# Layernorm of the first stage: per-token scaling moved from a token-major to a channel-major tile

## The chip, the cores and the metric

One core of a Trainium2 chip runs the whole kernel as one program. The metric is the device time of one execution in microseconds (us), median of three: 2240.97 us (2240.26 to 2244.55). In the profile PE is TensorE's matmuls and PEld its weight loads, DVE is VectorE, ACT ScalarE, POOL GpSimd, SP the engine that issues DMAs.

## The reference

The model has four blocks on 2048 tokens of 1024 values; each adds a layernorm of its output to x. The change touches only the first, an SConv network of width 128 and depth 4:

```python
def layernorm(x, w, b):
    mu = jnp.mean(x, axis=-1, keepdims=True)
    var = jnp.mean((x - mu) ** 2, axis=-1, keepdims=True)
    return (x - mu) * jax.lax.rsqrt(var + EPS) * w + b
...
h = jnp.einsum('blv,dv->bld', x, Win) + bin
def body(h, p):
    y = jax.nn.silu(layernorm(h, l1w, l1b))
    y = sconv(y, pr + 1j * pi, lr + 1j * li)
    h = h + y * scl
    y = layernorm(h, l2w, l2b)
    y = jax.nn.silu(jnp.einsum('bld,fd->blf', y, w1) + b1_)
    y = jnp.einsum('blf,df->bld', y, w2) + b2_
    return (h + y, None)
h = layernorm(h, lnl_w, lnl_b)
return jnp.einsum('bld,vd->blv', h, Wout) + bout
```

The other blocks are a low-rank gated feed-forward layer, causal attention with 32 heads, and a linear layer with mixed low-rank experts.

## The kernel before

The program has four stages, A to D, one for each block; every engine runs its part of each in turn. Stage A keeps `h` in SBUF channel-major: 128 channels on the partitions, 2048 tokens as columns. The tokens are cut into four groups q = 0 to 3 of 512 columns. Groups 0 and 1 are the two halves of one sequence, 2 and 3 of the other; the scan of an odd group starts from the end of the even one. Each group goes through four layers (layernorm i = 2l, convolution by two scans, layernorm i = 2l + 1, MLP) and a last layernorm (i = 8): nine layernorms a group, 36 in all. Each group has two PSUM banks, `B0` and `B0 + 1`, and its own working tiles `sq`, `cs`, `a1`, `SA`, `SB`, `y`.

A layernorm is a chain of steps on several engines, and each signals the next by a semaphore:

- `center` (PE, L633): four fp32 matmuls with 128 columns of `h` as weights and the centering matrix as the moving operand. They subtract the mean and turn the tile at once: the result in bank B0 has tokens on the partitions, 4 x 128 columns of channels.
- `keep` (ACT, L727): four squares with a running sum into `vs`, one for each 128 tokens.
- `eps` (DVE, L886): divide by 128 and add epsilon, on 4 columns. `power` (POOL, L941): to the power of -0.5.
- `scale` (DVE, L889): bank B0 times the token's factor, into `cs`.
- `turn` (PE, L639): four transposes of `cs` into bank B0 + 1, channel-major again.
- `affine` (ACT, L735): weight, bias and Silu or identity, from bank B0 + 1 into `y`.

After it come, in even layernorms, `inputs` (DVE, L895), `inputq` (POOL, L947), the two scans (L907, L908), `convp` and `conv` on DVE (L911 to L917) and `convq` on POOL (L952). In odd ones come four `up` matmuls (L648) with their activations `hid` (ACT, L739), the `down` product (L654) and `add` (DVE, L921). After the last layernorm come output products (`out`, L602 and L603), statistics on DVE (L163, L164) and the adding of x on POOL (L183).

`plan()` orders every queue of stage A: it holds a table of steps with an engine, a cost and what they come after, and lists them greedily, the step with the longest way to the end first. The engines then run their list strictly in that order, each step behind its own semaphore wait. The table also holds the first steps of stage B (names with `b_`), such as the split of its weights (`b_w13l`, L1315), so that they may fill gaps. The stage D line L2593, fp32 matmuls of one column, is not touched and serves as a reference for duration.

Of the kernel before, what the change touches and what calls it, by code (L numbers as in the profile page):

```python
# [235 lines left out]
class StageA:  # L236


    def __init__(self, k, x_src, x_dst, xn_dst):
# [35 lines left out]
        for i in range(4):  # L275
# [3 lines left out]
         self.rinv, self.rpow, self.rho, self.tabu, self.tab, self.center, self.keep, self.eps, self.inputq, self.convq, self.power,  # L279
         self.turn, self.scale, self.affine, self.scans, self.conv, self.up, self.silu, self.down, self.add,  # L280
         self.bias, self.omm) = k.sigs(
            "a_", "winh winl var rs nm xn tr xh xl wmm h0 rinv rpow rho tabu tab center keep eps inputq convq power turn "
# [32 lines left out]
    def plan(self):  # L315
# [8 lines left out]
        def ln(q, i, *after):  # L324
            add("pe", 1.1, ("center", q, i), *after)
            add("act", 1.2, ("keep", q, i), ("center", q, i))
            add("dve", .2, ("eps", q, i), ("keep", q, i))
            add("pool", 1.2, ("power", q, i), ("eps", q, i))
            add("dve", .75, ("scale", q, i), ("power", q, i))
            add("pe", .5, ("turn", q, i), ("scale", q, i))  # L330
            add("act", .8, ("affine", q, i), ("turn", q, i))
            return "affine", q, i
# [287 lines left out]
    def pe_step(self, e, name, q, i):  # L620
# [3 lines left out]
        if name == "center":  # L624
            if i % 2:
                e.wait_ge(*self.conv(nth["conv", q, i // 2]))
            elif i:
                e.wait_ge(*self.add(nth["add", q, i // 2 - 1]))
            else:
                e.wait_ge(*self.h0(2 * q + 2))  # L630
            for t in range(4):
                o = 512 * B0 + 128 * t
                m = e.matmul(k.PS[:, o:o + 128], hc[:, 128 * t:128 * t + 128], k.cmat, start=True, stop=True)  # L633
            m.then_inc(self.center.s, 1)
        elif name == "turn":
            e.wait_ge(*self.scale(nth["scale", q, i]))
            for t in range(4):
                o = 512 * (B0 + 1) + 128 * t
                m = e.transpose(k.PS[:, o:o + 128], W["cs"][:, 128 * t:128 * t + 128], k.ident)  # L639
            m.then_inc(self.turn.s, 1)  # L640
# [79 lines left out]
    def act_step(self, e, own, name, q, i):  # L720
        k, W, nth = self.k, self.W[q], self.nth
        B0 = 2 * q
        if name == "keep":
            e.wait_ge(*self.center(nth["center", q, i]))
            for t in range(4):
                c = slice(128 * t, 128 * t + 128)
                m = e.activation(W["sq"][:, c], k.bank(B0)[:, c], ACT.Square, accum_out=self.vs[:, q, t:t + 1])  # L727
            m.then_inc(self.keep.s, 1)
        elif name == "affine":
            e.wait_ge(*self.turn(nth["turn", q, i]))  # L730
# [2182 lines left out]
```

## Time and profile before

| | us |
|---|---|
| median of 3 runs | 2240.97 |
| the profiled execution, its time | 2240.26 |
| its span, first to last instruction | 2238.6 |
| first, last start of an affine | 63.6, 313.4 |
| TensorE busy, 130 to 314 us | 162.79 of 184 |
| VectorE busy, 130 to 314 us | 139.24 of 184 |
| mean granted TensorE clock, share of full | 0.974 |

The span is what the views divide; the execution's time has 1.7 us around it. Busy time is the union of an engine's instructions. An fp32 matmul is recorded twice, a transpose once, and the ends of matmuls are modelled: the step from one start to the next tells what TensorE is occupied for, not a record's length. "[idle before <-releaser]" behind a row is the idle time before it and what ended it.

### The profile page before, as it was taken

Reading aid. Unit: us, or ns where it says so; the run is one execution under the profiler, and the core shown is the slowest. Engines: PE = TensorE matmul, PEld = TensorE weight load, DVE = VectorE, ACT = ScalarE, POOL = GpSimd, SP = SyncE. Lnnn points to the kernel's source line nnn. Section 1 sums busy time; section 2 is a strip of 40 time slices with the busy share of each in tenths; the row PEclk is TensorE's granted clock in tenths of the full one; section 3 lists DMA queues with packets and bytes.
Section 4 is the critical chain, followed back from the end, with each engine's and each line's share of the span. In section 5 each row is a group of like instructions: output and inputs, shape, how many; then the busy total and the mean of one; then the engine's idle time right before and its main releaser. Section 6 shows DMA issues by size and latency. Waiting matters only on the chain.

```text
span 2238.6 us, 30651 instructions
## 1 busy us (share of the span) xinstructions
PE 2070.0 (92%) x10504; PEld 1468.4 (66%) x10504; DVE 1435.0 (64%) x3291; ACT 919.3 (41%) x1891; POOL 1000.0 (45%) x866
## 2 busy tenths in 40 slices
PE   5788977999999989989999999899998999999998
PEld 4545436888888879755556556465543787676687
DVE  8986789666667663477675776577679555444333
ACT  5755664223333333145554555455556232221111
POOL 1344677444444420038765677578763231210000
PEclk9999998999999999999999999999988999999999
DMA  5211275122222157412224632222223673343332
GB/s 181 94 81 51 93 237 204 38 76 76 76 76 76 66 188 262 105 41 61 78 66 126 176 81 72 75 76 60 67 73 105 209 239 132 132 174 109 113 114 93
DMA packets 139595, 249.25 MB, mean 111 GB/s; under 512 B 26910, under 2 KB 69790, under 8 KB 139216
## 3 DMA queue, kind: packets, MB, share of 16 engines
q1 hardware_dynamic: 128432, 227.37, 32.0%
q10 hardware_dynamic: 11008, 19.93, 2.8%
q8 instruction: 84, 1.38, 0.3%
q14 instruction: 71, 0.58, 0.1%
HBM read 139.48 MB, written 76.02 MB: 96 GB/s over the span
## 4 chain that ended last, share of the span: by engine, by line
PE 59%; POOL 13%; DVE 9%; issue 3%; ACT 2%; DMA 1%; SPq 1%; ACTq 1%; POOLq 0%; DVEq 0%
POOL c_S L2405 8%; PE PS L2574 5%; PE PS L2578 5%; PE PS L2575 5%; PE PS L2617 5%; PE PS L1113 3%; PE PS L1114 3%; PE PS L1115 3%; PE PS L1973 3%; PE PS L1988 3%; PE PS L1955 3%; PE PS L1146 2%; PE PS L1147 2%; PE PS L1148 2%; DVE PS L2297 2%
## 5 line engine op out<-in xcount | busy, mean ns | idle before, releaser
L2142 ACT ACTIVATE c_P<-PS 128x512 f32<-128x512 f32 (+3 forms) x768 | 357.6, 494 | 322.8 <-PE PS L1973 304.0
L1955 PE MATMUL PS<-c_K,c_Q 96*128 96x512 f32 (+3 forms) x768 | 278.0, 372 | 23.2 <-DVE cst L2297 14.6
L1973 PE MATMUL PS<-c_Q,c_K 97*128 97x512 f32 (+3 forms) x768 | 282.3, 381 | 7.8 <-DMA c_Q<-c_mT 5.0
L2405 POOL TENSOR_TENSOR c_S<-c_S,c_P 128x2048 f32<-128x2048 f32 (+3 forms) x94 | 272.5, 2899 | 8.5
L1973 PEld LDWEIGHTS PS<-c_Q,c_K 97*128 97x128 f32 x768 | 147.6, 194 | 175.5 <-ACT c_P L2142 97.9
L2293 DVE TENSOR_REDUCE cst<-PS 128x1 f32<-128x512 f32 x256 | 176.0, 687 | 90.9 <-PE PS L1955 90.2
L1955 PEld LDWEIGHTS PS<-c_K,c_Q 96*128 96x128 f32 x768 | 151.0, 197 | 79.7 <-DVE cst L2297 38.7
L1988 PE MATMUL PS<-c_P,c_V 128*32 128x512 f32 (+3 forms) x1536 | 168.7, 512 | 14.1 <-ACT c_P L2142 9.6
L2297 DVE CUSTOM_DVE_ANT_0 PS<-PS,maskw,cst 128x128 f32<-128x128 f32 (+3 forms) x256 | 142.9, 558 | 59.6 <-PE PS L1955 43.4
L199 POOL TENSOR_TENSOR maskw<-maskw,mhalf 128x1 f32<-128x1 f32 x64 | 38.0, 593 | 317.5 <-DVE maskw L168 317.2
L2297 DVE CUSTOM_DVE_ANT_0 PS<-PS,maskw 128x128 f32<-128x128 f32 (+3 forms) x256 | 126.5, 504 | 65.4 <-PE PS L1955 63.3
L1246 ACT ACTIVATE b_g<-PS 128x460 f32<-128x460 f32 x96 | 53.1, 554 | 270.7 <-PE PS L1120 269.8
L1358 DVE SCALAR_TENSOR_TENSOR b_pr<-b_g,b_a 128x460 f32<-128x460 f32 x192 | 157.4, 856 | 1.6
L1456 POOL TENSOR_TENSOR b_gp<-b_g 128x230 f32<-128x230 f32 x96 | 83.6, 871 | 165.4 <-DVE b_g L1343 165.2
L2384 POOL TENSOR_SCALAR_AFFINE_SELECT c_P<-c_P 128x512 f32<-128x512 f32 x128 | 86.2, 673 | 153.8 <-ACT c_P L2142 153.8
L1113 PE MATMUL PS<-b_w13h,b_xsh 128*128 128x460 f32 (+1 forms) x384 | 148.0, 385 | 7.1 <-DVE b_xsl L1331 7.0
L2574 PE MATMUL PS<-c_xth,d_xh 128*128 128x512 f32 x384 | 154.0, 401 | 0.0
L2575 PE MATMUL PS<-c_xtl,d_xh 128*128 128x512 f32 x384 | 149.6, 390 | 0.0
L1114 PE MATMUL PS<-b_w13l,b_xsh 128*128 128x460 f32 (+1 forms) x384 | 143.8, 374 | 0.0
L1115 PE MATMUL PS<-b_w13h,b_xsl 128*128 128x460 f32 (+1 forms) x384 | 142.9, 372 | 0.0
L1931 PE MATMUL PS<-c_xth,c_wh 128*128 128x512 f32 x304 | 125.7, 414 | 5.2 <-POOL c_wl L2226 2.3
L1343 DVE TENSOR_TENSOR b_g<-b_g,PS 128x460 f32<-128x460 f32 x96 | 60.4, 629 | 103.7 <-ACT b_g L1246 103.7
(291 smaller groups left out, 4862.4 us busy)
## 6 DMA issues: line engine op xcount, KB each, us to landing
a_xin<-in_x SPq DMA_DIRECT2D x32, 512.0 KB, 4.2
d_x<-scr SPq DMA_DIRECT2D x32, 512.0 KB, 4.4
c_Q<-c_qh SPq DMA_DIRECT2D x240, 64.0 KB, 2.0
scr<-a_xin SPq DMA_DIRECT2D x16, 512.0 KB, 6.2
b_xn<-scr SPq DMA_DIRECT2D x16, 512.0 KB, 5.5
b_x<-scr SPq DMA_DIRECT2D x16, 512.0 KB, 4.7
scr<-b_x SPq DMA_DIRECT2D x16, 512.0 KB, 2.6
scr<-b_y SPq DMA_DIRECT2D x16, 512.0 KB, 3.0
```

The source lines that it names most:

```text
L1113: e.matmul(o, self.xsh[:, par, i, :], wh[:, v, i, :], start=i == 0, stop=False)
L1114: e.matmul(o, self.xsh[:, par, i, :], wl[:, v, i, :], start=False, stop=False)
L1115: e.matmul(o, self.xsl[:, par, i, :], wh[:, v, i, :], start=False, stop=False)
L1955: e.matmul(bank[:, 0:hi - lo], self.Q4[0:96, 4 * (o % 3) + g, 128 * t:128 * t + 128], self.K4[0:96, HEADS[o % 8], lo:hi], start=True, stop ...
L1973: e.matmul(self.k.bank(i % 3)[:, 0:hi - lo], self.K4[0:97, HEADS[o % 8], 128 * kt:128 * kt + 128], self.Q4[0:97, 4 * (o % 3) + g, lo:hi], ...
L1988: m = e.matmul(k.bank(5)[32 * g:32 * g + 32, lo - 512 * half:512], self.V[:, kt, o // 8, HEADS[o % 8], :], P[:, g, 0:hi - lo], start=kt == ...
L2142: e.activation(self.P[:, R % 3, g, 0:hi - lo], self.k.bank(i % 3)[:, 0:hi - lo], ACT.Exp, scale=SCALE).then_inc(self.exp_s.s, 1)
L2293: e.tensor_reduce(m, r, AX, ALU.max).then_inc(self.mx_s.s, 1)
L2297: e.tensor_tensor_reduce(out=r, in0=r, in1=self.maskw[:, 512 - n:512], scale=1.0, scalar=m if lo > 0 else -3.0e38, op0=ADD, op1=ALU.max, a ...
L2405: e.tensor_tensor(S[:, :, 512 - n:512], S[:, :, 512 - n:512], P[:, :, 0:n], ADD).then_inc(self.psum_s.s, 1)
L2574: e.matmul(o, h, wh[:, c, cols], start=c == 0, stop=False)
L2575: e.matmul(o, h, wl[:, c, cols], start=False, stop=False)
```

## The change

The layernorm stays channel-major. `center` is now one fp32 matmul with the centering matrix as weights and 512 columns of `h` moving. `keep` is a single square of the bank into `sq`; a new step `kept` (ACT) copies the centered tile into `cs`. A new step `lvar` (PE) multiplies `sq`, 128 tokens at a time as weights, with a column of 1/128: the result in bank B0 + 1 is the variance, tokens on the partitions, 4 columns. `eps` adds epsilon from there, `power` is as before. `spread` (PE) takes the place of `turn`: four fp32 matmuls whose weights are one column of factors broadcast to 128 and whose moving operand is the identity, so that each token's factor stands on all partitions of bank B0 + 1. `scale` multiplies `cs` by that bank in place, after `kept`, and `affine` reads `cs`. The table of the planner gets these steps with new costs.

```diff
@@ -322,13 +322,15 @@
             steps[key] = engine, cost, [a for a in after if a]
 
         def ln(q, i, *after):
-            add("pe", 1.1, ("center", q, i), *after)
-            add("act", 1.2, ("keep", q, i), ("center", q, i))
-            add("dve", .2, ("eps", q, i), ("keep", q, i))
-            add("pool", 1.2, ("power", q, i), ("eps", q, i))
-            add("dve", .75, ("scale", q, i), ("power", q, i))
-            add("pe", .5, ("turn", q, i), ("scale", q, i))
-            add("act", .8, ("affine", q, i), ("turn", q, i))
+            add("pe", .86, ("center", q, i), *after)
+            add("act", .65, ("keep", q, i), ("center", q, i))
+            add("act", .65, ("kept", q, i), ("center", q, i))
+            add("pe", .9, ("lvar", q, i), ("keep", q, i))
+            add("dve", .2, ("eps", q, i), ("lvar", q, i))
+            add("pool", 1.0, ("power", q, i), ("eps", q, i))
+            add("pe", .9, ("spread", q, i), ("power", q, i))
+            add("dve", .75, ("scale", q, i), ("spread", q, i), ("kept", q, i))
+            add("act", .8, ("affine", q, i), ("scale", q, i))
             return "affine", q, i
 
         for t in range(NT):
@@ -628,16 +630,20 @@
                 e.wait_ge(*self.add(nth["add", q, i // 2 - 1]))
             else:
                 e.wait_ge(*self.h0(2 * q + 2))
+            e.matmul(k.bank(B0), k.cmat, hc, start=True, stop=True).then_inc(self.center.s, 1)
+        elif name == "lvar":
+            e.wait_ge(*self.keep(nth["keep", q, i]))
             for t in range(4):
-                o = 512 * B0 + 128 * t
-                m = e.matmul(k.PS[:, o:o + 128], hc[:, 128 * t:128 * t + 128], k.cmat, start=True, stop=True)
-            m.then_inc(self.center.s, 1)
-        elif name == "turn":
-            e.wait_ge(*self.scale(nth["scale", q, i]))
+                m = e.matmul(k.PS[:, 512 * B0 + 512 + t:512 * B0 + 513 + t], W["sq"][:, 128 * t:128 * t + 128], k.onediv,
+                             start=True, stop=True)
+            m.then_inc(self.lvar.s, 1)
+        elif name == "spread":
+            e.wait_ge(*self.power(nth["power", q, i]))
             for t in range(4):
                 o = 512 * (B0 + 1) + 128 * t
-                m = e.transpose(k.PS[:, o:o + 128], W["cs"][:, 128 * t:128 * t + 128], k.ident)
-            m.then_inc(self.turn.s, 1)
+                m = e.matmul(k.PS[:, o:o + 128], self.vs[:, q, 4 + t:5 + t].broadcast_to([128, 128]), k.ident,
+                             start=True, stop=True)
+            m.then_inc(self.spread.s, 1)
         elif name == "up":
             l, m = i // 4, i % 4
             if m == 0:
@@ -722,17 +728,17 @@
         B0 = 2 * q
         if name == "keep":
             e.wait_ge(*self.center(nth["center", q, i]))
-            for t in range(4):
-                c = slice(128 * t, 128 * t + 128)
-                m = e.activation(W["sq"][:, c], k.bank(B0)[:, c], ACT.Square, accum_out=self.vs[:, q, t:t + 1])
-            m.then_inc(self.keep.s, 1)
+            e.activation(W["sq"][:, :], k.bank(B0), ACT.Square).then_inc(self.keep.s, 1)
+        elif name == "kept":
+            e.wait_ge(*self.center(nth["center", q, i]))
+            e.copy(W["cs"][:, :], k.bank(B0)).then_inc(self.kept.s, 1)
         elif name == "affine":
-            e.wait_ge(*self.turn(nth["turn", q, i]))
+            e.wait_ge(*self.scale(nth["scale", q, i]))
             l = i // 2
             w, b, f = ((self.V("lnlw"), self.V("lnlb"), ACT.Identity) if i == 8 else
                        (self.V("ln2w", l), self.V("ln2b", l), ACT.Identity) if i % 2 else
                        (self.V("ln1w", l), self.V("ln1b", l), ACT.Silu))
-            e.activation(W["y"][:, :], k.bank(B0 + 1), f, scale=w, bias=b).then_inc(self.affine.s, 1)
+            e.activation(W["y"][:, :], W["cs"][:, :], f, scale=w, bias=b).then_inc(self.affine.s, 1)
         elif name == "hid":
             m = i % 4
             e.wait_ge(*self.up(nth["up", q, i]))
@@ -882,13 +888,12 @@
         hc = self.h[:, 512 * q:512 * q + 512]
         ts = slice(512 * (q % 2), 512 * (q % 2) + 512)
         if name == "eps":
-            e.wait_ge(*self.keep(nth["keep", q, i]))
-            e.tensor_scalar(self.vs[:, q, 0:4], self.vs[:, q, 0:4], 1.0 / 128, EPS, MUL, ADD).then_inc(self.eps.s, 1)
+            e.wait_ge(*self.lvar(nth["lvar", q, i]))
+            e.tensor_scalar(self.vs[:, q, 0:4], k.bank(B0 + 1)[:, 0:4], EPS, None, ADD).then_inc(self.eps.s, 1)
         elif name == "scale":
-            e.wait_ge(*self.power(nth["power", q, i]))
-            e.tensor_tensor(W["cs"][:, :].rearrange("p (t n) -> p t n", t=4), k.bank(B0).rearrange("p (t n) -> p t n", t=4),
-                            self.vs[:, q, 4:8].rearrange("p (t o) -> p t o", o=1).broadcast_to([128, 4, 128]), MUL
-                            ).then_inc(self.scale.s, 1)
+            e.wait_ge(*self.spread(nth["spread", q, i]))
+            e.wait_ge(*self.kept(nth["kept", q, i]))
+            e.tensor_tensor(W["cs"][:, :], W["cs"][:, :], k.bank(B0 + 1), MUL).then_inc(self.scale.s, 1)
         elif name == "inputs":
             e.wait_ge(*self.affine(nth["affine", q, 2 * i]))
             e.wait_ge(*self.tab(self.tabs[9, i] if q % 2 else 11))
```

The planner's new table reorders stage A's queues. TensorE before the change, in the middle of the layers (names end in their group's number; L633 is center, L639 turn, L648 up):

```order
L648 MATMUL PS<-a_y2,a_w1 128x512 [waits s_a_ldrest,s_a_affine]
L648 MATMUL PS<-a_y2,a_w1 128x512
L639 MATMUL PS<-cst,a_cs1 128x128 [waits s_a_scale]
L639 MATMUL PS<-cst,a_cs1 128x128 x3
L648 MATMUL PS<-a_y2,a_w1 128x512 [waits s_a_silu]
L639 MATMUL PS<-cst,a_cs3 128x128 [waits s_a_scale]
L639 MATMUL PS<-cst,a_cs3 128x128 x3
L648 MATMUL PS<-a_y2,a_w1 128x512 [waits s_a_silu]
L639 MATMUL PS<-cst,a_cs0 128x128 [waits s_a_scale]
L639 MATMUL PS<-cst,a_cs0 128x128 x3
L648 MATMUL PS<-a_y3,a_w1 128x512 [waits s_a_ldrest,s_a_affine]
L648 MATMUL PS<-a_y3,a_w1 128x512
```

The same part of the layers on TensorE after it (L633 is center, L637 lvar, L644 spread, L654 up):

```order
L633 MATMUL PS<-a_h,cst 128x512 [waits s_a_conv]
L644 MATMUL PS<-cst,a_vs 128x128 [waits s_a_power]
L644 MATMUL PS<-cst,a_vs 128x128 x3
L654 MATMUL PS<-a_y2,a_w1 128x512
L637 MATMUL PS<-cst,a_sq3 128x1 [waits s_a_keep]
L637 MATMUL PS<-cst,a_sq3 128x1 x3
L644 MATMUL PS<-cst,a_vs 128x128 [waits s_a_power]
L644 MATMUL PS<-cst,a_vs 128x128 x3
L654 MATMUL PS<-a_y0,a_w1 128x512 [waits s_a_ldrest,s_a_affine]
L654 MATMUL PS<-a_y0,a_w1 128x512
L644 MATMUL PS<-cst,a_vs 128x128 [waits s_a_power]
L644 MATMUL PS<-cst,a_vs 128x128 x3
```

Three turns behind the wait for `scale` are replaced by three spreads behind the wait for `power`, and an lvar behind the wait for `keep` stands among them. The up products of group 2 are spread further apart.

ScalarE before the change, at about the same place (L727 is keep, L735 affine, L739 hid):

```order
L735 ACTIVATE a_y0<-PS,a_vec 128x512 [waits s_a_turn]
L739 ACTIVATE a_hid3<-PS,a_vec 128x512 [waits s_a_up] x4
L727 ACTIVATE a_sq2,a_vs<-PS 128x128 [waits s_a_center]
L727 ACTIVATE a_sq2,a_vs<-PS 128x128 x3
L727 ACTIVATE a_sq1,a_vs<-PS 128x128 [waits s_a_center]
L727 ACTIVATE a_sq1,a_vs<-PS 128x128 x3
L727 ACTIVATE a_sq3,a_vs<-PS 128x128 [waits s_a_center]
L727 ACTIVATE a_sq3,a_vs<-PS 128x128 x3
L735 ACTIVATE a_y2<-PS,a_vec 128x512 [waits s_a_turn]
L727 ACTIVATE a_sq0,a_vs<-PS 128x128 [waits s_a_center]
```

ScalarE after it (L731 is keep, L734 kept, L741 affine, L745 hid):

```order
L741 ACTIVATE a_y1<-a_cs1,a_vec 128x512 [waits s_a_scale]
L745 ACTIVATE a_hid0<-PS,a_vec 128x512 [waits s_a_up] x2
L741 ACTIVATE a_y3<-a_cs3,a_vec 128x512 [waits s_a_scale]
L745 ACTIVATE a_hid0<-PS,a_vec 128x512 [waits s_a_up]
L745 ACTIVATE a_hid2<-PS,a_vec 128x512 [waits s_a_up] x2
L745 ACTIVATE a_hid3<-PS,a_vec 128x512 [waits s_a_up] x2
L731 ACTIVATE a_sq0<-PS 128x512 [waits s_a_center]
L734 COPY a_cs0<-PS 128x512 [waits s_a_center]
L745 ACTIVATE a_hid3<-PS,a_vec 128x512 [waits s_a_up] x2
L731 ACTIVATE a_sq2<-PS 128x512 [waits s_a_center]
L734 COPY a_cs2<-PS 128x512 [waits s_a_center]
L741 ACTIVATE a_y0<-a_cs0,a_vec 128x512 [waits s_a_scale]
```

Each keep of four instructions has become one, with a copy behind it in this piece.

## Rows read from the trace of the kernel before

**Rows 1.** the page's engine totals, whole span.

```profile
PE 2070.0 (92%) x10504; PEld 1468.4 (66%) x10504; DVE 1435.0 (64%) x3291; ACT 919.3 (41%) x1891; POOL 1000.0 (45%) x866
```

**Rows 2.** busy us by engine in four stretches; columns in the first line.

```profile
core 0: us, PE busy (x) PEld busy (x) DVE busy (x) ACT busy (x) POOL busy (x), PEclk, DMA share, GB/s
0.00:41.00 41.00, 17.63 (x96) 15.84 (x96) 33.48 (x146) 17.36 (x21) 6.67 (x13) 1.00 0.64 197
41.00:130.00 89.00, 69.01 (x400) 51.16 (x397) 80.34 (x140) 59.54 (x149) 32.08 (x28) 0.96 0.38 133
130.00:314.00 184.00, 162.79 (x589) 88.39 (x588) 139.24 (x230) 107.75 (x308) 107.76 (x83) 0.96 0.24 79
314.00:350.00 36.00, 23.09 (x99) 15.58 (x100) 34.16 (x66) 23.58 (x27) 24.94 (x22) 0.86 0.82 284
```

**Rows 3.** waits 130 to 314: who for whom, us, times, longest us.

```profile
DVE a_vs L886 <- ACT a_sq L727: 16.4, 13, 2.9
DVE a_h L921 <- PE PS L654: 6.2, 7, 1.5
PE PS L639 <- DVE a_cs L889: 9.5, 9, 2.7
```

**Rows 4.** instruction groups 130 to 314: count, busy us, mean ns, idle before.

```profile
L941 POOL TENSOR_TENSOR a_vs<-a_vs,mhalf 128x4 f32<-128x4 f32 x26 | 26.9, 1036 | 27.8 <-DVE a_vs L886 27.0
L889 DVE TENSOR_TENSOR a_cs<-PS,a_vs 128x512 f32<-128x512 f32 x26 | 17.7, 684 | 4.7 <-POOL a_vs L941 4.4
L886 DVE TENSOR_SCALAR a_vs<-a_vs 128x4 f32<-128x4 f32 x26 | 8.4, 330 | 16.4 <-ACT a_sq L727 16.4
```

**Rows 5.** every affine: min/median/max ns, first and last start.

```profile
L735 ACT ACTIVATE a_y<-PS,a_vec x36: 767/777/865, 63.6 to 313.4; 128x512 f32<-128x512 f32 x36
```

**Rows 6.** in time (start, us, engine): center and keep of one layernorm.

```profile
145.00 0.97 PEld L633 LDWEIGHTS PS<-cst,a_h 128*128 128x128 f32 x8 [3.06 <-DVE a_h L921]
145.00 1.16 PE L633 MATMUL PS<-cst,a_h 128*128 128x128 f32 x8 [2.23 <-DVE a_h L921]
146.19 0.28 ACT L727 ACTIVATE a_sq<-PS 128x128 f32<-128x128 f32 x1 [2.70 <-PE PS L633]
147.12 0.22 ACT L727 ACTIVATION_READ_ACCUMULATOR a_sq<-PS 128x1 f32 x1
```

**Rows 7.** in time: scale, turn and affine of another layernorm.

```profile
154.19 0.69 DVE L889 TENSOR_TENSOR a_cs<-PS,a_vs 128x512 f32<-128x512 f32 x1
154.93 0.42 PEld L639 LDWEIGHTS PS<-cst,a_cs 128*128 128x128 f32 x4 [0.78 <-DVE a_cs L889]
154.93 0.66 PE L639 MATMUL PS<-cst,a_cs 128*128 128x128 f32 x4 [0.54 <-DVE a_cs L889]
155.63 0.78 ACT L735 ACTIVATE a_y<-PS,a_vec 128x512 f32<-128x512 f32 x1 [0.42 <-PE PS L639]
```

**Rows 8.** weight loads in time: two of the 512-column matmuls in a row.

```profile
161.38 0.19 PEld L654 LDWEIGHTS PS<-a_hid,a_w 128*128 128x128 f32 x1 [0.24 <-issue]
161.81 0.19 PEld L654 LDWEIGHTS PS<-a_hid,a_w 128*128 128x128 f32 x1 [0.24 <-issue]
```

**Rows 9.** one-column fp32 matmuls in the last stage.

```profile
1845.99 1.98 PEld L2593 LDWEIGHTS PS<-cst,d_acc 128*128 128x128 f32 x16
L2593 PE MATMUL PS<-cst,d_acc x32: 164/250/250, 1846.2 to 2000.9; 128*128 128x1 f32 x32
```

**Rows 10.** ScalarE and VectorE operations nearest to the added ones.

```profile
L1216 ACT COPY b_xT<-PS x32: 569/583/608, 330.2 to 760.6; 128x512 f32<-128x512 f32 x32
L739 ACT ACTIVATE a_hid<-PS,a_vec 128x512 f32<-128x512 f32 x52 | 35.5, 691 | 25.2 <-PE PS L648 24.9
L921 DVE SCALAR_TENSOR_TENSOR a_h<-PS,a_vec,a_h 128x512 f32<-128x512 f32 x13 | 9.7, 747 | 6.4 <-PE PS L654 6.2
L712 ACT ACTIVATE a_tmp<-a_tables,a_sm 128x512 f32<-128x512 f32 x3 | 2.3, 751 | 2.7 <-DVE a_tables L867 2.7
```

**Rows 11.** instruction group 60 to 330: a VectorE preparation of the next stage.

```profile
L1315 DVE TENSOR_TENSOR b_w13l<-b_w,b_w13h 128x920 fp32r<-128x920 f32 x1 | 3.2, 3162 | 0.0
```

More of the change, by code:

```diff
@@ L278, in __init__ @@
         (self.winh, self.winl, self.var, self.rs, self.nm, self.xn, self.tr, self.xh, self.xl, self.wmm, self.h0,
-         self.rinv, self.rpow, self.rho, self.tabu, self.tab, self.center, self.keep, self.eps, self.inputq, self.convq, self.power,
-         self.turn, self.scale, self.affine, self.scans, self.conv, self.up, self.silu, self.down, self.add,
+         self.rinv, self.rpow, self.rho, self.tabu, self.tab, self.center, self.keep, self.kept, self.lvar, self.eps, self.inputq, self.convq, self.power,
+         self.spread, self.scale, self.affine, self.scans, self.conv, self.up, self.silu, self.down, self.add,
          self.bias, self.omm) = k.sigs(
-            "a_", "winh winl var rs nm xn tr xh xl wmm h0 rinv rpow rho tabu tab center keep eps inputq convq power turn "
+            "a_", "winh winl var rs nm xn tr xh xl wmm h0 rinv rpow rho tabu tab center keep kept lvar eps inputq convq power spread "
             "scale affine scans conv up silu down add bias omm")
```

## Prediction

> **What bounds the kernel now.** I read the page's totals first: TensorE is busy 92% of the span, VectorE 64%, GpSimd 45%, ScalarE 41% [rows 1]. That is an average over four stages, and the change touches only the first, so I then cut that stage into stretches [rows 2]. The layernorms run from 41 us to the last affine at 313.4 us [rows 5]; what comes after 350 us is the same work as before, only earlier or later. So the question is by how much the end of the layernorm chains moves.
>
> The stretches show two regimes. From 41 to 130 us VectorE is busy 80.3 of 89 us (90%) and TensorE 69.0 (78%): the sine tables, the first statistics and the low halves of the input fill VectorE, which is the bound. From 130 to 314 us it turns round: TensorE is busy 162.8 of 184 us (88.5%), idle for 21.2, VectorE 139.2 (76%), ScalarE and GpSimd 108 each (59%) [rows 2]. The waits say why VectorE is not full there: 16.4 us until the squares are kept and 6.2 us for the MLP's down product. TensorE in turn waits 9.5 us for the scaled tile ahead of the turn [rows 3]. So in the second regime four token groups share TensorE, and it is the nearest to a bound, but a part of its idle time belongs to the layernorm's chain of hops.
>
> Of the 36 layernorms, 26 have their power and scale in 130 to 314 us [rows 4], so 10 lie in the first regime.
>
> **The change part by part, TensorE.** The old center is 8 records (4 fp32 matmuls of 128 columns, each recorded twice) and its weight loads take 0.97 us together [rows 6]. The new one is a single matmul of 512 columns, 2 records; such records follow each other by 161.81 - 161.38 = 0.43 us [rows 8], so 0.86 us. The old turn is 4 records in 0.42 us [rows 7]. It goes; spread takes its place, 4 ordinary fp32 matmuls of 128 columns, the very shape of the old center: 0.97 us. New is lvar, 4 fp32 matmuls of one column. The last stage has just that form: 16 records in 1.98 us, 0.124 us each although each has one column, since each still loads 128 x 128 weights [rows 9]; 8 of them are 0.99 us. Sum before 0.97 + 0.42 = 1.39 us, after 0.86 + 0.99 + 0.97 = 2.82 us: 1.43 us more of TensorE for each layernorm. Bounds for lvar: nothing at all, if its loads went beside other matmuls, and 1.19 us, if each took as long as the old center with its way to ScalarE (145.00 to 146.19). I take 0.99, the row of the same form. Spread has a broadcast column as its weights, which no row shows; I bound it by the turn's 0.42 and twice the center's, 1.94, and take 0.97.
>
> The Trainium skill (TensorE: Matmul & The Clock Gate, Back-to-back issue gap) gives an isolated matmul of 1 to 64 columns some 60 cycles or a 25 ns floor, which would put lvar's 8 records at about 0.2 us. The 0.124 us a record [rows 9] speaks against using that here. The same page's Terms call the transpose mode four times faster for fp32; the old turn against the old center, 0.105 against 0.121 us a record with half the records [rows 6, 7], shows a factor of 2.3.
>
> **ScalarE.** Keep was 4 squares with their sums, from 146.19 to the last readout's end at 147.12 + 0.22 = 147.34: 1.15 us [rows 6]. Now it is one square over 512 columns and one copy. A copy of this shape from PSUM has a median of 0.58 us, a Silu 0.69 [rows 10]. I take 0.58 for both (bounds 0.28, the old single square, and 0.69), together 1.16: the load on ScalarE is the same, but the square is out 0.57 us sooner. The copy lies beside lvar, eps, power and spread, over 3 us, so it costs nothing; with that cover gone it would be 0.58. Affine reads SBUF now; an activation of that size from SBUF takes 0.75 against 0.78 [rows 10, 7].
>
> **VectorE and GpSimd.** Eps and power keep their size, mean 0.33 and 1.04 us [rows 4]. Scale multiplies an SBUF tile with a PSUM tile; the mean is now 0.68, and an operation with one of each takes 0.75 [rows 4, 10]: between 0 and +0.07 us, 26 times under 2 us, nothing taken. No DMA is moved by the change's own lines; the planner reorders all of stage A's queues, and the bytes are the same.
>
> **The path of one layernorm.** Keep -0.57, lvar +1.19 (the center's way from first load to reader, since no keep follows without it), spread against turn 1.19 - 0.70 = +0.49 (154.93 to 155.63) [rows 6, 7], affine -0.03: +1.08 us. The reordered queue shows the added work standing between matmuls of other token groups: where three turns stood between up products, three spreads, an lvar and a center stand now. Each is a wait point, and whatever is queued behind it on TensorE, up products of other groups mostly, stands too, and ScalarE's hidden activations with them.
>
> **The sum.** In the second regime 26 x 1.43 = 37.2 us of TensorE work is added to a stretch in which it is 88.5% busy. I let the share pass that is busy now: 37.2 x 0.885 = 32.9 us. Its two ends are 37.2 - 21.2 = 16.0, if every idle microsecond is used, and 37.2. The first regime is bound by VectorE, and I take 0 there; with that cover gone it is 10 x 1.08 = 10.8 us. At the end some preparation of the next stage can go earlier into the longer stage: the nearest row is a VectorE piece of 3.2 us [rows 11], and between 0 and 10 us of the 34.2 us that VectorE works in 314 to 350 us [rows 2] could move; I take 5. Result +32.9 - 5 = +27.9 us. The profiled execution took 2240.26 us (span 2238.6 and 1.7 around it), 0.7 below the median 2240.97. So 2240.3 + 27.9 = 2268.2, and I say 2268 us, 1.2% slower.
>
> **Rivals.** *A, the gaps take it.* TensorE uses all of its 21.2 us of idle time: 16.0 - 5 = +11, 2251 us. For it: more than half of the idle time is not the wait for the scaled tile (9.5 us) [rows 3]. Against it: the hops become longer, not shorter. Chance 0.13.
>
> *B, in-order stalls.* Lvar waits for a square and spread for the power at the head of TensorE's queue; six times an lvar stands straight behind its center, 0.58 us of idle each. All of 37.2 passes, the first regime shows 10.8, the six places 3.5: +51.5 - 5 = +46.5, 2287 us. Chance 0.16.
>
> *C, faster.* The wait for the squares is what holds VectorE: 16.4 us in 13 pieces [rows 3]. Each is cut by up to 0.57 us, 7.4 us together, 2233 us. It decides if TensorE has room for 1.43 us wherever the chain asks; 37.2 us against 21.2 idle speaks against it. Chance 0.06.
>
> *D, no change.* Stage A is bound by VectorE throughout, whose work does not change: 2240 us. The 76% speaks against it. Chance 0.05.
>
> *E, narrow matmuls are nearly free.* If lvar cost TensorE nothing, the addition is 0.44 us a layernorm: 26 x 0.44 x 0.885 - 5 = +5, 2245 us. Only 0.02, because of [rows 9]. This is where the skill's small-matmul gap would lead (with its 0.2 us, about 2250 us by my estimate).
>
> *F, spread is dear.* Four times the turn, 1.68 instead of 0.97 us: 26 x 0.71 x 0.885 = 16.3 us more, 2285 us. Chance 0.03. The factor is the one under Terms on the page named above.
>
> **How the numbers follow.** The forecast has 0.55 and a range of its own of 2256 to 2281. About 0.2% (4.5 us) is what a measurement of this kernel can tell from no change. Faster is C, 0.06; within 0.2% are D and half of E, 0.06; slower is the rest, 0.88. The range from 2247 to 2290 leaves out C, D, most of E and a few hundredths above B, together just under 0.2.
>
> **What would show it.** Right: the last affine starts near 341 us instead of 313.4; eight lvar records in about 1 us and eight spread records in the same; TensorE busy above 90% between 130 us and the last affine, VectorE under 70%; stages after it unchanged in length. The keep step shows one square of about 0.6 us, and VectorE's wait in front of eps now names TensorE. Wrong: a last affine before 320 us (then TensorE was not the bound), lvar records closer than 0.06 us, or a TensorE idle time that grows (then it is the length of the chain and the queue's order, rival B, not the amount of work).

## The result, and the profile after it

The changed kernel took 2277.82 us (median of 4 runs, 2274.99 to 2286.18), the kernel before 2240.94 (4 runs, 2240.26 to 2244.55). By these medians it is 37 us slower. The ratio, taken over fifteen runs of the changed kernel (2274.99 to 2287.11, median 2281.68), is 1.0177, with a 95% interval of 1.0158 to 1.0195: 40 us. I write 37 to 40 us below; one further execution, in a slow state at a granted clock of 0.649, took 2966.25 us and is in no other number here. The forecast was 2268 (+28), with a range of 2247 to 2290.

The profiled execution of the changed kernel has a span of 2287.7 us, longer than that of any of the fifteen runs (at most 2285.4), so its whole difference of 49.1 us from the span before [rows 1] must not be read as the price of the change. I read the first stage by its own two ends instead. One row each shows the transposes at the start of the next stage, which cannot begin before the first stage has handed over (columns: line, engine, operation, count, min/median/max ns, first and last start in us, forms). Kernel before:

```profile
L1075 PEld LDWEIGHTS PS<-cst,b_xn x128: 138/140/144, 329.3 to 760.2; 128*128 128x128 f32 x128
```

Changed kernel:

```profile
L1080 PEld LDWEIGHTS PS<-cst,b_xn x128: 137/140/230, 368.5 to 801.5; 128*128 128x128 f32 x128
```

So 368.5 - 329.3 = 39.2 of the 49.1 us come from the first stage. Another 8.5 us lie in the third stage, whose code is the same. It runs here from the first row to the second, before:

```profile
L1955 PEld LDWEIGHTS PS<-c_K,c_Q x768: 186/190/338, 930.7 to 1695.8; 96*128 96x128 f32 x192
...
L2574 PEld LDWEIGHTS PS<-c_xth,d_xh x384: 186/188/192, 1737.4 to 2228.8; 128*128 128x128 f32 x192
```

and after:

```profile
L1960 PEld LDWEIGHTS PS<-c_K,c_Q x768: 186/190/338, 971.4 to 1741.2; 96*128 96x128 f32 x192
...
L2579 PEld LDWEIGHTS PS<-c_xth,d_xh x384: 186/188/192, 1786.6 to 2278.0; 128*128 128x128 f32 x192
```

1737.4 - 930.7 = 806.7 us before, 1786.6 - 971.4 = 815.2 after. Over the fourteen traces of this case, one for each kernel, the same distance lies anywhere between 800.9 and 815.2, whatever was changed in the first stage. I read it as scatter from one execution to the next; no kernel was traced twice to show it. Every comparison below therefore gives the measured ratio as the price and the start of the next stage in the trace as a second reading. Where the two disagree by several microseconds, the size is open by as much.

The totals of the changed kernel's page:

```profile
PE 2130.1 (93%) x10720; PEld 1514.9 (66%) x10720; DVE 1433.9 (63%) x3291; ACT 919.1 (40%) x1675; POOL 998.4 (44%) x866
```

They hide the change again, as [rows 1] did: 92 became 93%. The stretches of [rows 2] (length, then busy time of each engine with its records, granted clock, DMA share, GB/s), changed kernel:

```profile
core 0: us, PE busy (x) PEld busy (x) DVE busy (x) ACT busy (x) POOL busy (x), PEclk, DMA share, GB/s
41.00:130.00 89.00, 76.08 (x417) 59.06 (x416) 75.41 (x132) 54.16 (x81) 29.97 (x26) 0.88 0.37 133
130.00:314.00 184.00, 172.63 (x677) 102.98 (x678) 111.96 (x170) 88.33 (x134) 77.38 (x60) 0.94 0.11 39
314.00:350.00 36.00, 32.76 (x107) 17.81 (x106) 30.41 (x67) 22.44 (x25) 32.51 (x25) 0.94 0.56 187
```

TensorE is now busy 172.6 of 184 us (94%, before 88.5%) and idle for 11.4 instead of 21.2. VectorE fell from 139.2 to 112.0 us and GpSimd from 107.8 to 77.4, since less of their work has come due by 314 us. For those two the stage is stretched, not loaded; TensorE has both.

The steps themselves, by their lines (same columns as the transposes above), changed kernel: affine, lvar, spread, keep, kept and eps.

```profile
L741 ACT ACTIVATE a_y<-a_cs,a_vec x36: 797/813/826, 65.3 to 357.6; 128x512 f32<-128x512 f32 x36
...
L637 PE MATMUL PS<-cst,a_sq x288: 167/250/371, 53.5 to 348.4; 128*128 128x1 f32 x144
...
L644 PE MATMUL PS<-cst,a_vs x288: 270/275/582, 60.6 to 353.8; 128*128 128x128 f32 x144
...
L731 ACT ACTIVATE a_sq<-PS x36: 576/597/616, 51.3 to 347.0; 128x512 f32<-128x512 f32 x36
...
L734 ACT COPY a_cs<-PS x36: 564/580/605, 53.0 to 347.5; 128x512 f32<-128x512 f32 x36
...
L892 DVE TENSOR_SCALAR a_vs<-PS x36: 129/160/164, 56.1 to 349.4; 128x4 f32<-128x4 f32 x36
```

The last affine starts at 357.6 us; before it was 313.4 [rows 5]. From it to the next stage's transposes there were 15.9 us, and now 10.9: the tail gives back 5.0 us. In the runs below this tail is anywhere from 10.6 (run 3) to 24.5 us (run 4), so it follows no simple rule.

The lateness builds up like this. The tenth affine, before:

```profile
133.49 0.78 ACT L735 ACTIVATE a_y<-PS,a_vec 128x512 f32<-128x512 f32 x1
```

and after:

```profile
138.46 0.80 ACT L741 ACTIVATE a_y<-a_cs,a_vec 128x512 f32<-128x512 f32 x1
```

so +5.0 us after ten layernorms; then +28.1 at the twentieth, +35.3 at the thirtieth, +44.2 at the last. Half of the lateness comes between the tenth and the twentieth.

Who waits for whom now, 130 to 358 us (waiting group, what released it, us in total, times, longest):

```profile
ACT a_y L741 <- DVE a_cs L896: 28.4, 12, 5.7
...
DVE a_cs L896 <- PE PS L644: 23.7, 15, 2.8
...
DVE a_h L926 <- PE PS L660: 19.1, 8, 4.2
...
DVE a_vs L892 <- PE PS L637: 14.6, 10, 5.0
PEld PS L644 <- POOL a_vs L946: 12.7, 11, 5.8
```

VectorE's 16.4 us until the squares [rows 3] are gone. In their place stand 14.6 us until lvar and 23.7 us until spread, and its wait for the down product rose from 6.2 to 19.1. One place of the timeline shows how (start, duration, then the instruction; in brackets the idle time before it):

```profile
249.83 1.03 PE L637 MATMUL PS<-cst,a_sq 128*128 128x1 f32 x8
249.91 0.86 PEld L637 LDWEIGHTS PS<-cst,a_sq 128*128 128x128 f32 x7
250.01 0.16 DVE L892 TENSOR_SCALAR a_vs<-PS 128x4 f32<-128x4 f32 x1 [5.02 <-PE PS L637]
250.25 1.98 POOL L946 TENSOR_TENSOR a_vs<-a_vs,mhalf 128x4 f32<-128x4 f32 x2 [4.17 <-DVE a_vs L892]
...
250.72 3.68 PE L660 MATMUL PS<-a_hid,a_w 128*128 128x512 f32 x8
...
254.24 1.95 PE L644 MATMUL PS<-cst,a_vs 128*128 128x128 f32 x16
...
255.33 0.69 DVE L896 TENSOR_TENSOR a_cs<-a_cs,PS 128x512 f32<-128x512 f32 x1
...
256.06 0.81 ACT L741 ACTIVATE a_y<-a_cs,a_vec 128x512 f32<-128x512 f32 x1 [5.67 <-DVE a_cs L896]
```

Two groups' powers are done at 252.23. Both spreads stand in TensorE's queue behind a down product and begin at 254.24, so they add 2 us of queueing to their own 0.97 each. ScalarE stands 5.67 us for the affine. I paired each center with its affine over all 36 layernorms, by their place in the queues: from the start of the one to the end of the other it took 10.3 us on average before and 13.5 after. I had counted +1.08 for the same path. The shortest time found for each hop, summed from center to affine, is 5.8 us before and 6.9 after, so the path itself grew by 1.0, as counted; the other 2.2 us of the average +3.2 are waits for a place in a queue.

### The profile page after: what moved, and what is told of

Read it like the earlier page. It is cut to its first block, busy times and chain, and to the rows that moved or that the text cites. A ratio compares the mean times of both kernels' runs of the same rounds, so it can differ in the third digit from the quotient of the medians.

```text
span 2287.7 us, 30903 instructions
## 1 busy us (share of the span) xinstructions
PE 2130.1 (93%) x10720; PEld 1514.9 (66%) x10720; DVE 1433.9 (63%) x3291; ACT 919.1 (40%) x1675; POOL 998.4 (44%) x866
## 4 chain that ended last, share of the span: by engine, by line
PE 63%; POOL 12%; DVE 8%; DMA 3%; issue 3%; SPq 2%; ACT 2%; ACTq 1%; DVEq 0%; POOLq 0%
POOL c_S L2410 7%; PE PS L2579 5%; PE PS L2583 5%; PE PS L2580 5%; PE PS L2622 5%; PE PS L1119 3%; PE PS L1118 3%; PE PS L1120 3%; PE PS L1978 3%; PE PS L1960 2%; PE PS L1993 2%; PE PS L1151 2%; PE PS L1153 2%; PE PS L1152 2%; PE PS L1936 2%
## 5 line engine op out<-in xcount | busy, mean ns | idle before, releaser
L2147 ACT ACTIVATE c_P<-PS 128x512 f32<-128x512 f32 (+3 forms) x768 | 357.6, 494 | 331.8 <-PE PS L1978 311.4
L2302 DVE CUSTOM_DVE_ANT_0 PS<-PS,maskw,cst 128x128 f32<-128x128 f32 (+3 forms) x256 | 142.8, 558 | 58.1 <-PE PS L1960 42.2
L1937 PE MATMUL PS<-c_xtl,c_wh 128*128 128x512 f32 x304 | 122.3, 402 | 0.0
```

What stands on the lines that cost most here:

```text
L2147: e.activation(self.P[:, R % 3, g, 0:hi - lo], self.k.bank(i % 3)[:, 0:hi - lo], ACT.Exp, scale=SCALE).then_inc(self.exp_s.s, 1)
L2302: e.tensor_tensor_reduce(out=r, in0=r, in1=self.maskw[:, 512 - n:512], scale=1.0, scalar=m if lo > 0 else -3.0e38, op0=ADD, op1=ALU.max, a ...
```

## The experiments

Two theories stood at the start. **Work**: the added TensorE time is what is paid, and the path's length is free, which is how the sum of the prediction was made. **Length**: the engines run their lists in a fixed order, so each microsecond on the layernorm's path makes all queues stand, TensorE's work or not. Runs 1, 2 and 5 add one of the two alone to the kernel before, with all queues in their old order. In the short diffs a line of + is added to the kernel named.

**1. TensorE's work alone.** Kernel before, center step, behind its signal: four one-column matmuls that nobody waits for.

```diff
             m.then_inc(self.center.s, 1)
+            for t in range(4):
+                e.matmul(k.PS[:, 512 * B0 + 512 + t:512 * B0 + 513 + t], hc[:, 128 * t:128 * t + 128], k.onediv,
```

> The kernel before with four one-column fp32 matmuls added behind each center, after its signal, into columns that turn overwrites later; nobody reads them, and the planner's table and so all orders are unchanged. Per layernorm +0.99 us of TensorE and nothing on the chain of hops. Work theory (TensorE's added work is passed on with its busy share of 130 to 314 us): 26 x 0.99 x 0.885 = +23 us, 2264 us, and more if the ten layernorms ahead of 130 us show too (up to +32). Length theory (the longer chain of hops is what costs): under +5 us. Order theory (the new queues are worse): 0.

Measured: 2254.74 us (9 runs), 1.0059 (1.0038 to 1.0079), some 13 us. In its profiled execution, the slowest of the nine (2259.81), the next stage's transposes begin 20.7 us later:

```profile
L1078 PEld LDWEIGHTS PS<-cst,b_xn x128: 138/140/144, 350.0 to 781.0; 128*128 128x128 f32 x128
```

The 36 x 0.99 = 35.6 us of added work cost 13 to 21: between two and three fifths of it are taken by gaps. That is less than the 23 of the work theory, and more than the 5 that the length theory allowed.

**2. Length alone, as far as TensorE goes.** Kernel before, keep step: two more squares over the whole tile, each waited for, in front of the four real ones. TensorE gets nothing; ScalarE is occupied for the added time.

```diff
             e.wait_ge(*self.center(nth["center", q, i]))
+            for _ in range(2):
+                own(e.activation(W["sq"][:, :], k.bank(B0), ACT.Square))
+                own.wait()
```

> The kernel before with two squares over 512 columns ahead of each keep, on ScalarE: about +1.2 to 1.4 us on the chain of every layernorm, nothing on TensorE, all orders unchanged. Length theory: as much as the change or a little more, +37 x 1.2 / 1.08 = +41 us, 2282 us. Work theory: TensorE has no more to do and ScalarE goes from 59% to some 76% busy: under +12 us, below 2253 us. Order theory: 0.

Measured: 2284.74 us, 1.0185 (1.0149 to 1.0221). ScalarE's timeline of this kernel shows what a layernorm pays, 144.03 to 145.29 = 1.26 us and then the old keep:

```profile
144.03 1.23 ACT L726 ACTIVATE a_sq<-PS 128x512 f32<-128x512 f32 x2 [4.01 <-PE PS L633]
145.29 0.28 ACT L730 ACTIVATE a_sq<-PS 128x128 f32<-128x128 f32 x1
...
146.31 1.24 ACT L726 ACTIVATE a_sq<-PS 128x512 f32<-128x512 f32 x2
```

Its next stage begins 42.2 us later:

```profile
L1078 PEld LDWEIGHTS PS<-cst,b_xn x128: 137/140/144, 371.5 to 803.1; 128*128 128x128 f32 x128
```

This is more than the whole change costs, without a single TensorE instruction: 0.0185 x 2241 = 41.5 us for 1.26 us of path, 33 us for each. A group has nine layernorms; if the four groups ran free of each other, 1.26 us on each would make 11 us. It costs nearly as if all 36 stood in one chain (45 us). I put this down to the four groups sharing the same ordered queues. TensorE's busy time from 41 to 320 us and its clock, for this kernel:

```profile
41.00:320.00 279.00, 218.11 (x900) 0.91 0.20 72
```

against before:

```profile
41.00:320.00 279.00, 234.25 (x993) 0.96 0.30 102
```

TensorE stands idle for 61 instead of 45 us of these 279, so it is not the bound here. ScalarE is busy for 184 us of them, 66%. No run adds the squares to ScalarE off the path, so its occupied time is not separated from the path's length here; run 7 lengthens the path without ScalarE.

**3. The spread's form.** Changed kernel, the four spread matmuls as transposes of the same broadcast column: 4 records instead of 8.

```diff
-                m = e.matmul(k.PS[:, o:o + 128], self.vs[:, q, 4 + t:5 + t].broadcast_to([128, 128]), k.ident,
-                             start=True, stop=True)
+                m = e.transpose(k.PS[:, o:o + 128], self.vs[:, q, 4 + t:5 + t].broadcast_to([128, 128]), k.ident)
```

> The changed kernel with spread as four transposes of the broadcast column in place of four fp32 matmuls: 4 records for 8, so 0.42 for 0.97 us of TensorE, and a path shorter by up to 0.49 us, same order and same output. Work theory against the changed kernel: 26 x 0.55 x 0.94 = -13 us, 2265 us, or -19 with all 36. Length theory: 0.49 of 1.08 us goes, 0.45 x 37 = -17 us, 2261 us. Order theory: no change, 2278 us.

Measured: 2274.33 us, 1.0142 (1.0108 to 1.0177), 3.5 us less than the changed kernel by medians, 8 by the ratios, and its next stage begins 5.4 us sooner (363.1 for 368.5). The intervals overlap, so its sign is likely and its size open. By work alone the four records less (0.97 - 0.42 = 0.55 us) would be worth 26 x 0.55 x 0.885 = 13 us. By length, the shortest time from spread's start to scale's fell from 1.20 to 0.78 us, and 0.42 x 33 = 14 us. Both theories promised more than came: the price of an added microsecond did not hold for one taken away here. TensorE's clock is the lowest of all these kernels, 0.89 from 41 to 320 us:

```profile
41.00:320.00 279.00, 249.69 (x993) 0.89 0.21 74
```

**4. The planner's costs alone.** Kernel before, with the changed costs of the steps that it has (center 0.86, keep 0.65, power 1.0).

```diff
-            add("pe", 1.1, ("center", q, i), *after)
-            add("act", 1.2, ("keep", q, i), ("center", q, i))
+            add("pe", .86, ("center", q, i), *after)
+            add("act", .65, ("keep", q, i), ("center", q, i))
...
-            add("pool", 1.2, ("power", q, i), ("eps", q, i))
+            add("pool", 1.0, ("power", q, i), ("eps", q, i))
```

> The kernel before with only the planner's costs of its center, keep and power set to the new table's (0.86, 0.65, 1.0): no instruction is added, only the queues are reordered. Work and length theory: within 5 us of 2241. Order theory: a good part of the 37 us, over 2251 us.

Measured: 2241.34 us (10 runs), 0.9999 (0.9987 to 1.0012). The new costs of the old steps reorder the queues and change nothing in the time. The order that the added steps bring about is not tested by this.

**5. Half the length.** As run 2 with one square (0.63 us).

> The kernel before with one square over 512 columns ahead of each keep, half of act_chain: some +0.7 us on each layernorm's chain and nothing on TensorE. If length is paid in proportion (act_chain: 43 us for 1.37 us): +22 us, 2263 us. If there is slack that takes a first piece: under +10 us. If it is a jump of the clock or of the queues: anything near +40 us.

Measured: 2261.96 us, 1.0092 (1.0069 to 1.0115): 20.6 us for 0.63, again 33 us for each microsecond. The two sizes lie on one line through zero; by the intervals the smaller is 15 to 26 us and the larger 33 to 50. VectorE's waits of this kernel, 41 to 320 us, show where it enters:

```profile
DVE a_vs L888 <- ACT a_sq L729: 32.1, 23, 3.5
```

against before in the same stretch:

```profile
DVE a_vs L886 <- ACT a_sq L727: 16.6, 14, 2.9
```

0.63 us on 36 keeps is 22.7 us; VectorE's wait for the squares grew by 15.5 us and from 14 to 23 places.

**6. Work and length together.** Runs 1 and 5 in one kernel.

> act_half and pe_work together on the kernel before: +0.7 us of chain and +0.99 us of TensorE off the chain for each layernorm, orders unchanged. If the two add: +22 + 13 = +35 us, 2276 us, which would be the size of the change with neither its operations nor its orders. If the longer of the two hides the other: +22 to +25 us, 2265 us.

Measured: 2262.24 us, 1.0087 (1.0067 to 1.0107). Nothing is added to run 5's 1.0092: while the path makes the queues stand, TensorE does the extra work in the gaps. At these sizes the two prices do not add; one hides the other. By the traces' start of the next stage it is 24.7 us against 19.6 and 20.7, so a few microseconds may be left.

**7. Lvar as a step, on the old kernel.** The planner gets an lvar step (0.9, TensorE) between keep and eps, eps waits for it, its result is not read.

```diff
-            add("dve", .2, ("eps", q, i), ("keep", q, i))
+            add("pe", .9, ("lvar", q, i), ("keep", q, i))
+            add("dve", .2, ("eps", q, i), ("lvar", q, i))
```

> The kernel before with the step lvar alone: four one-column fp32 matmuls of sq between keep and eps, a planned step of 0.9, whose result nobody reads. +0.99 us of TensorE and +1.19 us of chain, keep and turn as before. By length in proportion (31 us for 1 us) +37 us and with work added +50 us, 2291 us; if one hides the other +37 us, 2278 us. If lvar were what the change costs, no more and no less: 2278 us as well.

Measured: 2274.70 us, 1.014 (1.0121 to 1.0159), 31 us. Its next stage begins 40.4 us later:

```profile
L1082 PEld LDWEIGHTS PS<-cst,b_xn x128: 138/140/231, 369.7 to 801.2; 128*128 128x128 f32 x128
```

The same kind of four matmuls cost 13 us beside the path (run 1) and 31 on it, or 21 and 40 by the starts of the next stage. The shortest way from keep to eps grew by 1.1 us (from 1.16 to 1.17 + 1.09), so this is 28 to 37 us for each microsecond, with nothing added to ScalarE: in line with runs 2 and 5. The lateness of the tenth, twentieth, thirtieth and last affine (8.3, 28.7, 34.1, 43.0 us) also resembles that of the changed kernel. So this one new step accounts for most of the change, 31 of 40 us by the ratios and all of it by the starts. Its queues are in a new order too, which this run does not separate.

**8 to 11. Can the path be shortened?** If one microsecond more costs 33 us, one less might bring as much. Run 8 leaves eps out, in the plan too (epsilon is not added); the factor 1/128 goes into the square's scale. Run 9 keeps the plan and the queues of before, and puts both into the square, with a bias column from SBUF:

```diff
-                m = e.activation(W["sq"][:, c], k.bank(B0)[:, c], ACT.Square, accum_out=self.vs[:, q, t:t + 1])
+                m = e.activation(W["sq"][:, c], k.bank(B0)[:, c], ACT.Square, scale=float(128 ** -0.5), bias=k.cst[:, 385:386],
+                                 accum_out=self.vs[:, q, t:t + 1])
```

Run 10 splits center in two halves in two banks with a signal each, so that the first two squares run beside the second half:

```diff
-                o = 512 * B0 + 128 * t
+                o = 512 * (B0 + t // 2) + 128 * (t % 2)
...
-            m.then_inc(self.center.s, 1)
+                if t % 2:
+                    m.then_inc(self.center.s, 1)
```

Run 11 is 9 and 10 together.

> The kernel before with eps left out: the squares are scaled in the activation, epsilon is not added, and power follows keep directly. The chain is shorter by 0.17 us, a hop and whatever eps waits in VectorE's queue. Length theory: -0.25 x 31 = -8 us, 2234 us, more if the queue's wait counts. Work theory: VectorE has 36 x 0.3 us less, under 3 us, 2239 us.

> The kernel before without the step eps, full computation and all orders kept: the squares are taken of the scaled value plus a constant whose square, summed over 128 channels, is epsilon (the cross term sums to zero, as the values are centered), so that the sum is variance plus epsilon and power follows keep. The planner still counts the step. Length theory: -0.25 x 31 = -8 us, 2234 us. If the +7 us of no_eps came from its reordered queues, this one is at or below 2242 us; if it came from the missing step itself, 2249 us again.

> The kernel before with center in two halves in the group's two banks, each with its own signal, so that the first two squares run beside the second two center matmuls: no instruction added, orders kept, the chain shorter by half of center's 0.97 us. Length theory: -0.48 x 31 = -15 us, 2227 us. Work theory: no change, 2242 us. It can be worse if ScalarE, once at the first square, now stands waiting for the second half with others behind it: up to +5 us.

> sq_eps and keep_pipe together: the chain is shorter by 0.73 us, TensorE's and ScalarE's work is unchanged, VectorE has 36 small steps less. Length theory in proportion: -23 us, 2219 us. If the gains end where TensorE has no idle time left: about 20 us of idle between 130 and 314 us, not below 2222 us. Work theory: 2240 us.

Measured: run 8, 2248.75 us, 1.0031 (1.002 to 1.0041); run 9, 2247.17, 1.0027 (1.0016 to 1.0038); run 10, 2242.37, 0.9999 (0.999 to 1.0008); run 11, 2245.87, 1.0019 (1.0007 to 1.0031). No version brings anything, and three of the four are slower. Run 9 has a plain reason. Its squares:

```profile
L727 ACT ACTIVATE a_sq<-PS,cst 128x128 f32<-128x128 f32 x144 | 50.8, 378 | 26.7 <-PE PS L633 26.6
```

and those of before (busy us, mean ns, idle before):

```profile
L727 ACT ACTIVATE a_sq<-PS 128x128 f32<-128x128 f32 x144 | 37.8, 285 | 29.5 <-PE PS L633 29.4
```

378 - 285 = 93 ns for each, 0.37 us for a keep: the bias column eats more than the missing eps step saves. From the first square to power it takes at least 1.56 us, and 1.42 before, so run 9 did not shorten the path but made it longer. The Trainium skill (ScalarE: Activation LUTs, What ACT_TABLE_LOAD costs) says that each per-partition operand adds about 93 ns to an activation; the trace agrees to the nanosecond.

Run 10 is clean: the same queues, less path, no time. From center's first weight load to the first square it takes at least 0.75 us, and 1.20 before; from center to affine's end it is 10.3 us on average, as before. Its VectorE waits from 41 to 320 us:

```profile
DVE a_vs L888 <- ACT a_sq L729: 14.9, 13, 2.9
...
DVE a_h L924 <- PE PS L655: 11.7, 10, 2.7
```

and two more of before:

```profile
DVE a_h L921 <- PE PS L654: 8.8, 8, 2.7
...
DVE a_cs L889 <- POOL a_vs L941: 4.9, 8, 1.1
```

The wait for the squares lost 1.7 us and the wait for the down product gained 2.9. In run 11 it is the wait for the power that grows, from 4.9 to 15.8 us:

```profile
DVE a_cs L891 <- POOL a_vs L944: 15.8, 11, 3.2
...
DVE a_h L924 <- PE PS L655: 12.7, 8, 3.5
```

A layernorm that is ready sooner waits for its turn in a queue whose order fits the old durations. That is argued from the waits; no run here has a new order made for the shorter path, except run 8 (at least 1.20 us from the first square to power), where the planner made one and it lost 7 us.

**12. The order in the changed kernel.** Only the planner's costs, nearer to what the trace shows:

```diff
-            add("pe", .86, ("center", q, i), *after)
+            add("pe", 1.0, ("center", q, i), *after)
...
-            add("pe", .9, ("lvar", q, i), ("keep", q, i))
+            add("pe", 1.1, ("lvar", q, i), ("keep", q, i))
...
-            add("pool", 1.0, ("power", q, i), ("eps", q, i))
-            add("pe", .9, ("spread", q, i), ("power", q, i))
+            add("pool", 1.2, ("power", q, i), ("eps", q, i))
+            add("pe", 1.1, ("spread", q, i), ("power", q, i))
```

> The changed kernel with other costs in the planner's table (center 1.0, lvar and spread 1.1, power 1.2), nothing else. If the loss is the work and the length: within 6 us of 2278. If it is an unlucky order: another order should differ by over 10 us.

Measured: 2289.08 us, 1.021 (1.0197 to 1.0223), with the same instructions as the changed kernel: 11 us slower by the medians, 7 by the ratios, and 5.8 by the start of the next stage (374.3 for 368.5). So the order of the queues is worth 6 to 11 us in this kernel. The loss is not in the layernorms: the last affine starts at 355.6, 2.0 us earlier than in the changed kernel, and the tail from there to the next stage is 18.7 us where it was 10.9. No version run here beats the kernel before.

## Why the prediction was right in its range and wrong in its reason

**What was right.** Slower, and by a size near it: +28 forecast, +37 to +40 measured. The durations came out as read from their rows. Lvar: seven weight loads in 0.86 us at 249.91, so 0.98 for eight, where 0.99 was taken from [rows 9]. Spread: sixteen records in 1.95 us, 0.122 each, so the broadcast column costs what ordinary weights cost; rival F (0.21) is refuted by this and so is E by lvar's 0.123. Keep: 0.60 and kept 0.58, as taken. The path's +1.08 us is +1.0 by the shortest hops. The tail's cover was taken as 5 and measured as 15.9 - 10.9 = 5.0; as the other kernels' tails spread from 10.6 to 24.5 us, that this one fits is luck. TensorE is over 90% busy behind 130 us and VectorE at 61%, and VectorE's wait before eps names TensorE, as said.

**What was off and did not matter.** Affine reads SBUF and takes 0.81 us, not 0.75 (before 0.78): +0.03 instead of -0.03. Eps takes 0.16 us from PSUM, where its mean was 0.33 with a few long ones (median 0.17), and scale 0.69.

**What failed: "The sum".** It multiplied TensorE's added work by its busy share, 37.2 x 0.885 = 32.9, and let the path's +1.08 us go for nothing. Run 1 shows work of that kind, beside the path, at 13 to 21 us for 35.6; runs 2 and 5 show a longer path at 33 us for each microsecond, and run 7 at 28 to 37. 1.08 x 33 = 36 us, and 37 to 40 was measured. That the 32.9 came near is luck: two different prices happen to give similar sums here. The prediction had the path's length too, under "The path of one layernorm", and charged nothing for it. A plain sum of both prices is refuted by run 6 at its sizes (0.63 us of path, 35.6 of work).

**A rival that stands.** Run 1 adds 35.6 us of work, and the whole change 36 x 1.43 = 51.5. If gaps take the first part and the remaining 15.9 us pass in full, work alone would give 29 to 37 us, close to what was measured. In the changed kernel TensorE is idle for only 24 of the 279 us from 41 to 320, so little is left for gaps to take. No run puts all of the work beside the path. What is shown is that length costs as much without the work, and that the same work costs 18 to 20 us more on the path, in its new order, than beside it.

**The first regime** was taken at 0, since VectorE was the bound. The tenth affine is 5.0 us late, about half of the 10.8 that I gave as its price without cover. The last affine was expected near 341 us and starts at 357.6. That mark was wrong by the sum itself: the 5 us of the tail are gained behind the last affine, so it should have read 313.4 + 32.9 = 346. Of the 11 us that remain, 5.0 are the first regime's; the second regime cost 39.2 us and not 32.9.

**The marks.** I had written that a growing idle time of TensorE would speak for the length. It fell, from 21.2 to 11.4 us between 130 and 314 (and to 18.1 us if one goes on to the last affine at 357.6), and still runs 2 and 7 speak for the length. The mark was bad: the change adds work and length at once, and the work fills the gaps that the length opens. Only runs that add one of the two could tell.

**The rivals.** A, that gaps take most of it, is wrong here, though it is near to what happens to work off the path (run 1). B had the mechanism, steps that stand in ordered queues and hold others up, and priced it at +46.5, too dear since it let all of the work pass as well. C had VectorE's wait for the squares as the lever and D had VectorE as the bound throughout: that wait is gone, VectorE's work is the same, and the kernel is slower; and run 10 shows that even without added work a shorter way to the squares brings nothing.

**What stays open.** How much of the price is TensorE's lower clock: from 41 to 320 us it was granted 0.96 before, 0.93 after, 0.94 to 0.95 in runs 1, 5 and 6, 0.91 in run 2, 0.90 in run 7 and 0.89 in run 3. These are means over stretches at either level, 1 for 2.4 GHz and 0.5 for 1.2. Run 2 has more idle time on TensorE than before and a lower clock, but runs 3 and 7 have less idle time (29 and 32 us of the 279, before 45) and a clock lower still, so idle time does not sort them, and no run here holds the clock and changes the rest. Why a shorter path brings nothing is read from waits only. And the orders that come with the new steps may be worth several microseconds either way (run 12).

## What to carry to other kernels

Where several groups of work share engines that run fixed lists, ask first what a new step adds to the path of each piece, times all pieces, not only those of one group; here about 33 us for each microsecond on 36 layernorms. Work off that path was cheaper (13 to 21 us for 36), and in the one combination tried the two did not add. The reverse did not hold: with a list made for the old durations a shorter step gave nothing back (run 10), so a step taken away has to be tested, with the order made anew.

## What the hardware did that I had not expected

A bias column from SBUF makes a small square 93 ns longer (378 against 285 ns); an immediate scale alone, in run 8, leaves it at 290. Four transposes in place of four fp32 matmuls (run 3) halve the records of the spread but brought only 3.5 to 8 us, with the mean granted clock down from 0.93 to 0.89. The unchanged third stage took between 800.9 and 815.2 us from trace to trace, so one profiled execution can be 10 us off in a place that nobody touched.
